# A long one-core kernel with a scan: shorter router ranking, another start of the scan, half of the first logits done one stage earlier

## What was changed

The ranking writes one tile, `beats`, with fourteen short comparisons (`>=` against lower indices, `>` against higher ones) in place of two full comparisons, a mask and an addition; the gate turn stands after `value(4)`. For the first period softplus takes max(x, 0) from PSUM on VectorE in place of ScalarE's Relu; the step sizes are spread by TensorE straight into the two decay bank pairs, where one Exp works in place; the first input product reads its spread factor from PSUM. Three units of each of the first two periods, not four, have their C product on GpSimd; the list for three late periods is reordered. In the mix, TensorE computes the first chunk's logits of batch 0 between the transposes, ScalarE copies them to `first_logits`, and the FFN's first chunk computes those of batch 1 alone; its accumulator takes the same memory and is zeroed after use. In every FFN tile the difference of the logits comes before the maxima. The end of the mix uses more banks and buffers for its transposes, and VectorE casts batch 1's pieces. The parts that follow are cut from the diff.

```diff
             factor(3)
             project(1)
             value(4)
+            turn_gates()
             project(2)
             value(5)
+            factor(4)
             project(3)
             value(6)
-            turn_gates()
-            factor(4)
             factor(5)
             factor(6)
...
-            other = score[:].unsqueeze(2).to_broadcast([P, NT, EXPERTS, EXPERTS])
-            own = score[:].unsqueeze(3).to_broadcast([P, NT, EXPERTS, EXPERTS])
-            link(nc.vector.tensor_tensor(gt[:], other, own, ALU.is_gt))
-            link(nc.vector.tensor_tensor(eq[:], other, own, ALU.is_equal))
+            for e in range(EXPERTS):
+                for rivals, compare in ((slice(0, e), ALU.is_ge), (slice(e + 1, EXPERTS), ALU.is_gt)):
+                    size = len(range(EXPERTS)[rivals])
+                    if size:
+                        nc.vector.tensor_tensor(beats[:, :, e, rivals], score[:, :, rivals],
+                                                score[:, :, e:e + 1].to_broadcast([P, NT, size]), compare).then_inc(chain, 1)
+                        links[0] += 1
             low_hidden(0)
             product(1)
-            link(nc.vector.tensor_tensor(eq[:], eq[:], tri[:].unsqueeze(1).to_broadcast([P, NT, EXPERTS, EXPERTS]), ALU.mult))
-            link(nc.vector.tensor_tensor(gt[:], gt[:], eq[:], ALU.add))
+            dve.wait_ge(padded, 1 + EXPERTS)
+            dve.wait_ge(chain, links[0])
+            link(nc.vector.tensor_reduce(rank[:], beats, AX_X, ALU.add))
+            link(nc.vector.tensor_scalar(mask[:], rank[:], float(TOP_K), None, ALU.is_lt))
+            link(nc.vector.tensor_tensor(comb, prob[:], mask[:], ALU.mult))
+            link(nc.vector.tensor_reduce(den[:], comb, AX_X, ALU.add))
+
+            link(nc.vector.tensor_scalar(big[:], den[:], 1e-9, None, ALU.is_gt))
+            link(nc.vector.tensor_scalar(half[:], big[:], -1.0 / TOP_K, 1.0 / TOP_K, ALU.mult, ALU.add))
             low_hidden(1)
...
             link(nc.vector.tensor_scalar(den[:], den[:], 1e-9, None, ALU.add))
             link(nc.vector.reciprocal(rden[:], den[:]))
             link(nc.vector.tensor_tensor(rden[:], rden[:], big[:], ALU.mult))
             link(nc.vector.tensor_tensor(comb, comb, rden[:].unsqueeze(2).to_broadcast([P, NT, EXPERTS]), ALU.mult))
             link(nc.vector.tensor_tensor(mask[:], mask[:], half[:].unsqueeze(2).to_broadcast([P, NT, EXPERTS]), ALU.mult))
             nc.vector.tensor_tensor(comb, comb, mask[:], ALU.add).then_inc(comb_ready, 1)
-            low_hidden(3)
+            low_hidden(2)
+            product(3)
             dve.wait_ge(gates_turned, 1)
             nc.vector.tensor_copy(gates_s[:, 0, :], turned).then_inc(gates_ready, 1)
             nc.vector.tensor_copy(logit_sb[:], turned).then_inc(comb_ready, 1)
             dve.wait_ge(gates_ready, 1)
             nc.vector.tensor_tensor(gates_s[:, 1, :], turned, gates_s[:, 0, :].bitcast(F32), ALU.subtract
                                     ).then_inc(gates_ready, 1)
+            low_hidden(3)
...
-POOL_UNITS, LATE_POOL_UNITS = (0, 3, 7, 10, 13), (0, 4, 8, 12)
+FIRST_POOL_UNITS, POOL_UNITS, LATE_POOL_UNITS = (0, 4, 12), (0, 4, 8, 11, 13), (0, 4, 8, 12)
...
 
     r = s % UPP
-    return r in (LATE_POOL_UNITS if late_step(s // UPP) else POOL_UNITS)
+    w = s // UPP
+    return r in (FIRST_POOL_UNITS if w < len(FIRST_POOL_UNITS) - 1 else LATE_POOL_UNITS if late_step(w) else POOL_UNITS)
 
...
+FIRST_SPREADS = ((0, 0), (1, 0), (0, 1), (1, 1), (1, 2), (0, 2), (1, 3), (0, 3))
...
-            def replicate(i, kind, h):
-                out, done = claim(("r", i, kind, h))
-                pe.wait_ge((delta_done, du_done)[kind], 1)
-                nc.tensor.matmul(out, spread[:, i * P:(i + 1) * P],
-                                 dd[:, kind, h * CT:(h + 1) * CT], start=True, stop=True).then_inc(done, 1)
...
+            def spread_step(i):
+
+                if i >= HSR:
+                    wait_states(pe, i - HSR)
+                wait_delta(pe, 0)
+                for h in range(HALVES):
+                    mm = nc.tensor.matmul(hs[:, i % HSR, h * CT:(h + 1) * CT], spread[:, i * P:(i + 1) * P],
+                                          dd[:, 0, h * CT:(h + 1) * CT], start=True, stop=True)
+                mm.then_inc(spread_done, 1)
+
+            def spread_du(i):
+
+                pe.wait_ge(du_done, 1)
+                for h in range(HALVES):
+                    out, done = claim(("r", i, h))
+                    nc.tensor.matmul(out, spread[:, i * P:(i + 1) * P], dd[:, 1, h * CT:(h + 1) * CT], start=True, stop=True
+                                     ).then_inc(done, 1)
...
+            pe.wait_ge(soft, HALVES + 1)
+            skip(0, 0)
+            for kind, i in FIRST_SPREADS:
+                (spread_step, spread_du)[kind](i)
...
                 for h in range(HALVES):
                     x, free = ready(act, "t", k, dc, h)
                     nc.scalar.activation(dd[:, 0, h * CT:(h + 1) * CT], x, ACT.Abs).then_inc(soft, 1)
+                    if w == 0:
+                        continue
...
             def replica(i):
                 for h in range(HALVES):
-                    x, free = ready(act, "r", i, 1, h)
+                    x, free = ready(act, "r", i, h)
+                    if i == 0:
+                        act.wait_ge(dbu_done, 1)
                     nc.scalar.activation(rep[:, i, 1, h * CT:(h + 1) * CT], x, ACT.Copy).then_inc(free, 1)
...
                 if s < NI:
-                    for h in range(HALVES):
-                        x, free = ready(act, "r", i, 0, h)
-                        nc.scalar.activation(hs[:, s % HSR, h * CT:(h + 1) * CT], x, ACT.Exp, scale=scale).then_inc(free, 1)
+                    act.wait_ge(spread_done, s + 1)
+                    nc.scalar.activation(hs[:, s % HSR, :], hs[:, s % HSR, :], ACT.Exp, scale=scale).then_inc(da_done, 1)
+                    return
...
+            nc.scalar.activation(neg_a[:], neg_a[:], ACT.Exp).then_inc(neg_done, 1)
             act.wait_ge(neg_done, 2)
+            for kind, i in FIRST_SPREADS:
+                (decay, replica)[kind](i)
...
             def inputs(s):
 
-                wait_du(dve, s)
                 dve.wait_ge(bc_in[0], 2 * 16)
-                nc.vector.tensor_tensor(dbu[:, s % DBR, :], rep[:, s, 1, :], bc[:, 0, 0, :], ALU.mult).then_inc(dbu_done, 1)
+                if s == 0:
+                    x = [ready(dve, "r", 0, h)[0] for h in range(HALVES)]
+                    product = pb[:].rearrange("p h t -> p (h t)")
+                else:
+                    wait_du(dve, s)
+                    product = rep[:, s, 1, :]
+                nc.vector.tensor_tensor(dbu[:, s % DBR, :], product, bc[:, 0, 0, :], ALU.mult).then_inc(dbu_done, 1)
...
-            step_add(nc.vector, dve, 0)
+            dve.wait_ge(soft, HALVES + 2)
+            for h in range(HALVES):
+                x, free = ready(dve, "t", 0, 0, h)
+                own = dd[:, 0, h * CT:(h + 1) * CT]
+                nc.vector.scalar_tensor_tensor(own, x, 0.0, own, ALU.max, ALU.add).then_inc(free, 1)
             step_du(nc.vector, dve, 0)
+            dve.wait_ge(neg_done, 1)
+            nc.vector.tensor_scalar(neg_a[:], neg_a[:], -1.0, None, ALU.mult).then_inc(neg_done, 1)
...
+            def logits(m):
+
+                if m == 0:
+                    pe.wait_ge(kept["phi_split"], 1)
+                    pe.wait_ge(xt_low, KC)
+                    pe.wait_ge(gate_done, KC)
+                wait(pe, logits_read, m - 1)
+                for k in range(KC):
+                    mm = split_products(nc, pg[:, m % 2, :], [x[:, k, 0, m * P:(m + 1) * P] for x in xt_s],
+                                        [w[:, k, :] for w in kept["phi_s"]], k == 0, k == KC - 1)
+                mm.then_inc(logits_mm, 1)
...
-            for key in TURNS:
+            for g, key in enumerate(TURNS):
+                if g < 2 * MT and g % 2 == 0:
+                    logits(g // 2)
                 turn(*key)
...
+            def logits_out(m):
+
+                act.wait_ge(logits_mm, m + 1)
+                nc.scalar.activation(first_logits[:, m, :], pg[:, m % 2, :], ACT.Copy).then_inc(logits_read, 1)
...
@@ -1853,11 +1919,11 @@
 
         @block.tensor
         def _(pe):
-            def logits(c, m):
+            def logits(c, m, first):
                 if m == 0:
                     pe.wait_ge(phi_split, c + 1)
-                wait(pe, l_copied, BATCH * (MT * c + m))
-                for b in range(BATCH):
+                wait(pe, l_copied, m if first else BATCH * (MT * c + m) - MT)
...
+            pool.wait_ge(exp_done, BATCH * MT)
+            pool.wait_ge(diff_done, MT)
+            nc.gpsimd.memset(acc, 0.0).then_inc(init_done, 1)
...
+                    smalls = 3 * m + 1 if first else 2 * t + MT
+                    dve.wait_ge(l_copied, m + 1 if first else BATCH * (t + 1) - MT)
+                    wait(dve, split_done, 2 * t)
```

(54 more changed lines are left out.)

203 lines of the change are left out of this document (100 added, 103 removed).

## The computation

```python
# cond = mixture of experts: 1 shared + top 2 of 8 routed, gates by sigmoid(x @ router_w.T + t_bias)
sel_scores = s + router_bias
_, topk_idx = jax.lax.top_k(sel_scores, TOP_K)        # ties go to the lower index
...
# attn = bidirectional Mamba, per direction:
delta = jax.nn.softplus(dt @ dt_w + dt_b)
dA = jnp.exp(d_t[..., None] * A)
h = dA * h + (d_t * u_t)[..., None] * B_t[:, None, :]  # 16 states per channel, 1024 steps
y_t = jnp.einsum('bdn,bn->bd', h, C_t)
...
x = x + attn(cond(x))          # gate of both directions, projection
# cond2 masks x per channel; ffn = soft mixture of 64 experts with 32 slots each
logits = jnp.einsum('bmd,dnp->bmnp', x, phi)
dispatch = jax.nn.softmax(logits, axis=0)              # over the 2 batches: a tanh of their difference
combine = jax.nn.softmax(logits.reshape(bsz, m, n * p), axis=-1)
slots = jnp.einsum('bmd,bmnp->bnpd', x, dispatch)
y = jnp.einsum('bnpd,nde->bnpe', slots, W) + b
out = x + jnp.einsum('bnpd,bmnp->bmd', y, combine)
```

## Baseline

| what | value |
|---|---|
| median of 3 runs | 1503.99 us (1496.24 to 1504.71) |
| profiled execution, its own time | 1497.88 us |
| its span | 1496.1 us |
| busy: TensorE / VectorE / ScalarE / GpSimd | 1192.6 / 1144.7 / 776.7 / 888.8 us |
| VectorE scans (189 + 67) | 432.1 + 152.7 us |
| GpSimd input products (254) | 592.7 us |
| C product, VectorE (189), one | 1.223 us |
| C product, GpSimd (67), one | 2.358 us |
| FFN logits on TensorE (384 matmuls) | 98.5 us |

### Profiler output for the unedited kernel

One profiled execution on the slowest core, in us unless ns is written; L12 is line 12 of the kernel. 1 busy time (PEld: TensorE's weight loads), 2 busy tenths in 40 slices (PEclk: granted clock), 3 DMA queues, 4 the chain that ended last, 5 costly groups with the idle time before them and its releaser, 6 DMA issues. The chain is left out here.

```text
span 1496.1 us, 14658 instructions
## 1 busy us (share of the span) xinstructions
PE 1192.6 (80%) x4924; PEld 662.2 (44%) x4924; DVE 1144.7 (77%) x1021; ACT 776.7 (52%) x1038; POOL 888.8 (59%) x395
## 2 busy tenths in 40 slices
PE   5999976898638897559887375483687999999998
PEld 4788822232203232113322021121245788787887
DVE  4444457999999999999999999999775644545444
ACT  4344466667545776555775465464255534343330
POOL 4430016999999999999999999999711000000000
PEclk9999988899859989769999688595799999999999
DMA  5244226432363233355223626321105030303012
GB/s 198 97 155 137 99 71 223 154 149 76 135 246 134 108 141 152 106 195 197 78 106 116 213 96 247 140 102 67 59 0 197 1 142 1 141 0 126 0 43 70
DMA packets 46144, 176.37 MB, mean 118 GB/s; under 512 B 6001, under 2 KB 10609, under 8 KB 33666
## 3 DMA queue, kind: packets, MB, share of 16 engines
q1 hardware_dynamic: 46082, 175.60, 32.1%
HBM read 142.82 MB, written 32.77 MB: 117 GB/s over the span
## 5 line engine op out<-in xcount | busy, mean ns | idle before, releaser
L1233 POOL TENSOR_TENSOR scan_dbu<-scan_rep,scan_bc 128x1024 f32<-128x1024 f32 x254 | 592.7, 2363 | 39.5 <-ACT scan_rep L1130 35.6
L1314 DVE TENSOR_TENSOR_SCAN scan_hs<-scan_hs,scan_dbu 128x1024 f32<-128x1024 f32 x189 | 432.1, 2286 | 16.7 <-ACT scan_hs L1159 15.1
L1159 ACT ACTIVATE scan_hs<-scan_rep,scan_neg_a 128x1024 f32<-128x1024 f32 x252 | 280.8, 1118 | 300.2 <-DVE scan_hc L1326 273.3
L1047 PE MATMUL scan_ysum<-scan_hc,scan_sel 128*32 128x512 f32 x1008 | 169.4, 803 | 208.9 <-DVE scan_hc L1326 193.1
L1326 DVE TENSOR_TENSOR scan_hc<-scan_hs,scan_bc 128x1024 f32<-128x1024 f32 x189 | 231.1, 1223 | 6.0
L1047 PEld LDWEIGHTS scan_ysum<-scan_hc,scan_sel 128*32 128x32 f32 x1008 | 35.0, 128 | 320.9 <-issue 266.7
L1239 POOL TENSOR_TENSOR scan_hc<-scan_hc,scan_bc 128x1024 f32<-128x1024 f32 x67 | 158.0, 2358 | 10.3 <-DVE scan_hc L1314 10.0
L1314 DVE TENSOR_TENSOR_SCAN scan_hc<-scan_hs,scan_dbu 128x1024 f32<-128x1024 f32 x67 | 152.7, 2279 | 2.0 <-POOL scan_dbu L1233 1.0
L927 PE MATMUL late_banks<-late_xin,scan_inwf 128*128 128x512 f32 x256 | 115.5, 605 | 0.0
L32 PE MATMUL ffn_sl<-ffn_tanh_s,xm_s 128*128 128x512 f32 x384 | 106.0, 411 | 2.3 <-DVE ffn_tanh_s L2057 2.3
L32 PE MATMUL moe_first<-moe_x_s,moe_w_s 128*128 128x512 f32 x384 | 98.3, 399 | 8.3 <-DVE moe_w_s L434 8.3
(11 more groups left out here) (236 smaller groups left out, 1711.7 us busy)
## 6 DMA issues: line engine op xcount, KB each, us to landing
scan_rep<-dd_rows SPq DMA_DIRECT2D x60, 1024.0 KB, 5.6
scan_bc<-bc_rows SPq DMA_DIRECT2D x32, 512.0 KB, 5.5
ffn_wt<-in_ew SPq DMA_DIRECT2D x16, 1024.0 KB, 7.6
dd_rows<-scan_dd SPq DMA_DIRECT2D x15, 1024.0 KB, 3.8
scan_bc<-gate_rows SPq DMA_DIRECT2D x24, 256.0 KB, 4.8
scan_inwf<-fold SPq DMA_DIRECT2D x12, 512.0 KB, 3.9
cond<-scan_bc SPq DMA_DIRECT2D x16, 256.0 KB, 3.1
y_all<-scan_yo SPq DMA_DIRECT2D x6, 512.0 KB, 3.1
```

What stands on the lines that cost most here:

```text
L1047: mm = nc.tensor.matmul(ysum[i * D32:(i + 1) * D32, h, :], sel[:], hc[:, (s0 + i) % HCR, h * CT:(h + 1) * CT], start=False, stop=last, til ...
L1159: nc.scalar.activation(hs[:, s % HSR, :], rep[:, e % REPS, 0, :], ACT.Exp, scale=scale).then_inc(da_done, 1)
L1233: nc.gpsimd.tensor_tensor(dbu[:, s % DBR, :], rep[:, e % REPS, 1, :], bc[:, j, 0, :], ALU.mult).then_inc(dbu_done, 1)
L1314: nc.vector.tensor_tensor_scan(states, hs[:, s % HSR, :], dbu[:, s % DBR, :], 0.0, ALU.mult, ALU.add).then_inc(scan_done, 1)
```

## Forecast, written ahead of the run

Three places, each with its own limit: TensorE waiting for VectorE (router), VectorE's pace (scan), gapless TensorE (FFN). Gains of 5, net 2 and net 10 us sum to 17 to 18: 1486 us, range 1475 to 1497.

## On the chip

The kernel now needs 1.4% less time.

The changed kernel takes 1479.55 us (median of 4 runs, 1475.89 to 1484.29). The kernel before took 1500.12 us (median of 4, 1495.40 to 1504.71). The ratio is 0.9862, 95% interval 0.9838 to 0.9886: faster by 1.4%. The profiled execution of the changed kernel took 1475.89 us, the fastest of its four, with a span of 1474.1 us.

What follows compares the result with a forecast made beforehand.

Steps and rivals of the forecast that it cites:

- FFN: First FFN chunk: 48 logits matmuls leave it, 1.4 us per tile and more in the first, 14 us saved.
- Mix: Logits go between the transposes: groups and turns take 21 us against 16 us available; 4 us come back.
- Router: Router: short comparisons replace full ones, TensorE's 2.06 us wait before the gate products goes; 5 us saved, and it stays.
- Start of the scan: Two Relu passes, ScalarE's 4.80 us wait and a copy leave the path; the first scan starts 3 us earlier.
- Moved C products: Scan: two C products go from GpSimd to VectorE, costing 2.4 us; earlier feeding of the rings returns about half.
- The way to a slower kernel that was named: Logits at 2.6 us per group, mix grows by FFN's saving, moved products paid in full, scan start unchanged: about 1506 us.

## Review

### Why the prediction was right, and where it was off

The prediction was 1486 us, faster by over 1%, with 1475 to 1497 as its range. The kernel took 1479.55 us in place of 1500.12, so direction, range and the main mechanism were right. Of the 6.5 us between forecast and result, 3.9 belong to the kernel before, whose median was 1503.99 us when the forecast was made and 1500.12 beside the changed kernel; the gain itself was 20.6 us where 17 to 18 were forecast. **The main cause of the gain is the first chunk of the FFN, which shrank from 66.15 to 53.10 us in the first pair of profiles because half of its logits are computed in the mix, while the mix grew by only 1.0 us.** With that move alone undone the kernel took 1490.55 us, 11.0 us more. Term by term the forecast was off in both directions, so that the sum came this near is in part luck.

- **FFN: 14 us forecast (its terms, 8 times 1.4 and 2.2 more in the first tile, make 13.4); 13.05 measured in the first pair of profiles, 9.5 to 13.1 over all of them.** Both its parts are real. A tile fell from 6.38 to 5.04 us (forecast 1.4 us each). With the matmuls left in the FFN and also kept in the mix, the chunk took 62.40 us, so leaving them out is worth 9.3 us. With none in the mix it took 64.78 us: the twelve matmuls of its first tile took 5.42 us after TensorE had idled 5.19 us, and 3.00 us after it had worked through the mix. The granted clock in those stretches was 0.52 and 1.00 of full speed, nearly the lower of its two levels (1.2 GHz) and the upper one (2.4 GHz). The Trainium skill says the same on its page "TensorE: Matmul & The Clock Gate", section "What's actually happening": the default state is the throttled one, and activity releases it. These two runs agree. The kernel before entered the FFN near the lower level (5.20 and 4.38 us for its first tile in two profiles). The change keeps TensorE at work up to 2.11 us before the FFN, but that does not secure the clock: of ten profiled executions with the logits moved, five kept 1.00 and took 53.1 us for the chunk, and five fell to about 0.5 within ten us and took 54.4 to 55.8. What decides it is open.

- **Mix: 4 us forecast to come back, 1.0 measured, of which the logits cost 0.25. This is the term that was mis-sized most**, in the sentence that eight groups of logits and sixteen turns (TensorE's transposes) take 21 us against the 16 us that lie before the last turns, which would even make 5. That delay came about: groups and turns took 19.2 us where 15.8 were free, and the last turns begin 3.4 us after they could. The step from there to the end of the mix failed. VectorE must follow the turns, and at that time it is in a subtraction of 3.28 us, most of it a wait for GpSimd's. Without any logits between the turns they started 3.3 us earlier against the masked x, and VectorE came to them only 0.24 us earlier (4.43 us after the masked x in place of 4.67). So the logits went into a gap that nobody had counted as one. The rows of the kernel before do not show that gap; there VectorE did its subtraction later and waited 1.72 us for ScalarE's copies of the turns:

```profile
1130.43 1.29 DVE L1756 TENSOR_TENSOR xm_s<-mix_tr,xm_s 128x512 fp32r<-128x512 f32 x2 [1.72 <-ACT xm_s L1601]
```

By these rows it is the changed order at the end of the mix, which the forecast left out, that puts VectorE's work in front; no run undoes that order alone. The other 0.5 to 0.8 us by which the mix grew come with the other edits there: without logits it took 60.70 us, against 59.92 and 60.19 before. When VectorE took GpSimd's piece too, and the last group of logits went behind the last turns, the mix became 0.64 us shorter.

- **Router: 5 us forecast; 4.7 in the first pair of profiles, about 3 by more of them.** With the old ranking put back alone the stage ended 3.2 us later. The old comparisons and their sum did go, and so did TensorE's wait of 2.06 us in front of the gate products. But the forecast took the sum at the 3.29 us of its row, and some 2 us of those were a wait for GpSimd's split. That wait stayed: two of the small instructions behind the ranking, 0.2 to 0.3 us each by their shapes, took 2.38 and 2.18 us beside the split, and TensorE idled 3.66 us for a piece of VectorE's that stood behind them. Putting that piece in front of them ended the stage 3.2 us earlier, of which 2.0 are the edit's, since that run was 1.2 us ahead before it.

- **Start of the scan: 3 us earlier forecast, 2.4 measured.** ScalarE's wait of 4.80 us, which was to leave the path, stayed as one of 4.32. The old start put back alone cost 2.32 us at the first scan, and 2.0 at the end of the first period.

- **Moved C products: 2.4 us less half of it, so 1.2 us of loss forecast; the loss was all of the 2.4 us.** Moved back, they made the first period 1.27 us shorter and the second 1.10, when one wait of 0.63 us that is not theirs is taken off. The whole scan became 1.5 us shorter, but only because waits for TensorE's sums of states, which come and go with either number of products, stood in that run. "About half of that back" was a guess, and nothing of it was given back.

- **The reordered list of three late periods: nothing forecast, about 2 us gained.** With the old list put back alone the last four periods of the scan took 211.35 us in place of 209.32. The two profiles of the kernel before took 211.44 and 212.77, and the eleven of kernels with the new list 208.15 to 209.33. This term was left at nothing without a reason.

- **The rest of the scan is scatter.** The 2.8 us that the whole scan gained between the first two profiles are that list and 3.2 us in periods 4 to 12 (471.27 to 468.12), less the moved products. The same nine periods took 468.07 us in a second profile of the unchanged kernel, and up to 471.85 in kernels edited elsewhere. In one wait of this kind the chain could be followed: at a granted clock of 0.76 eight matmuls took 6.11 us in place of 3.70, ScalarE's decay came late, and VectorE waited 2.35 us for it.

- The way to a slower kernel that was named, logits at 2.6 us per group in the mix, did not happen: between the turns six of them take 1.63 us. Another of its conditions, the moved products paid in full, did. Its 1506 us left the router's 5 us out.

So the mix gave back 3 us less than forecast and the list added 2, and the router, the moved products, the start of the scan and the FFN at the lower clock each gave less than forecast.

### What to carry to other kernels

Before you charge a stage for work put into it, ask which engine ends the stage, and whether that engine is free at the moment the delayed work arrives: here 3.4 us of delay on TensorE cost about 0.25 us, because VectorE was in an instruction that GpSimd's had lengthened. Ask it of the changed order of work, since the order before did not have this gap. Work moved into a stretch where TensorE waits can pay twice where the stretch behind starts at the low clock, but count the second part as a chance: here it came in full in five of ten executions. And when a tiny VectorE instruction shows 2 us, look at GpSimd's row beside it, put what other engines wait for in front of that instruction, and do not book those 2 us as saved when you remove it: here the wait fell on the next one.

### What the hardware showed beyond that

- An instruction of VectorE that waits for GpSimd is recorded as busy, with no idle time before it: 2.38 us for a product of 128 columns that takes 0.29 us alone, 3.28 us for a subtraction that takes 1.18 us (2.35 for two). The mean of a group hides it; the ends of the two engines' rows, side by side, show it.
- The time of one kernel goes with its mean granted clock in most runs. The four runs of the changed kernel took 1475.89, 1479.03, 1480.06 and 1484.29 us at 0.899, 0.895, 0.893 and 0.889; the five with the logits back in the FFN go in the same order, from 1486.24 us at 0.897 to 1495.12 at 0.887. Elsewhere it is looser: the kernel before took 1497.08 us at 0.888 and 1502.86 at 0.891. A single profile of each kernel can so differ by several us that no edit made; here the pair that was compared first shows 22 us, and the medians 20.6.
